# A final projection and gate computed in two passes with Strassen's seven quarter products

### Which function is being tuned?

```python
# x: (2, 2048, 1024) fp32
xn = layernorm(x)
qkv = xn @ w_qkv.T + b_qkv              # 32 query heads, 8 key/value heads, 32 wide
ctx = attention(rope(q), rope(k), v)    # causal block-sparse mask, 64-wide blocks
s = ctx @ w_dense.T + b_dense           # 4096 x 1024 by 1024 x 1024
H = xn @ W.T + b                        # 4096 x 1024 by 1024 x 1024
z = xn @ A                              # rank 32
# routing: H and z @ LiMEs.T at every second token, each divided by its largest magnitude
# over all tokens, averaged, softmax over 8 experts, soft top 2, normalized: weights
p_mix = weights @ LiMEs
g = silu(H + (z * p_mix) @ Bmat * 0.5)
out = x + s * g
```

### What does the change do?

The finish becomes two passes over all tokens: the first computes the dense projection and stores it as `dense_parts`, the second computes the gate, multiplies and adds x. Each pass takes blocks of 256 tokens by 1024 columns as a 2 by 2 matrix product of quarters, and computes it with seven products in place of eight (the Winograd form of Strassen's scheme). The sums of weight quarters are made by POOL during the projection. The sums of the moving side are made by VectorE in the finish, from context and turned x that are now stored as fp32 and split into high and low parts there, for the next 512 tokens while the products of the present ones run. The products are combined by VectorE from the banks. Routing is no stage of its own: its steps are placed in single rounds of the first pass, one round being 256 tokens (`q` in the code, 16 a pass). The seven fp16 weight parts of the first pass are loaded during attention, those of the second pass are loaded over them as the first pass ends. The first group of heads, which was loaded beside routing, is loaded at the start of attention. The estimate of POOL's time in the program that orders the attention's work goes from 3800 to 1300.

```diff
-    xt_parts = nc.dram_tensor("xt_parts", [2, STEPS, P, KC * TG], F16).ap()
-    ctx_parts = nc.dram_tensor("ctx_parts", [2, GROUPS, NCH, P, TG], F16).ap()
-    w_parts = nc.dram_tensor("w_parts", [2 * KC, 2, P, D], F16).ap()
+    z_parts = nc.dram_tensor("z_parts", [RANK, B * S], F32).ap()
+    xt_parts = nc.dram_tensor("xt_parts", [STEPS, KC, P, TG], F32).ap()
+    ctx_parts = nc.dram_tensor("ctx_parts", [GROUPS, NCH, P, TG], F32).ap()
+    w_parts = nc.dram_tensor("w_parts", [2, PARTS, P, KU * 2 * OUTW], F16).ap()
+    dense_parts = nc.dram_tensor("dense_parts", [B * S, D], F32).ap()
...
-            route(nc, limes, stages, both, ident32, pair_odd, zstack, load_group, banks)
...
+            w_first = stage.enter_context(nc.sbuf_tensor("w_first", [P, PARTS, KU, 2, OUTW], F16))
+            w_first_loaded = stage.enter_context(nc.semaphore("w_first_loaded"))
+            def load_first_weights(eng):
+                for part in range(PARTS):
+                    eng.dma_start(w_first[:, part, :, :, :].rearrange("p u a d -> p (u a d)"),
+                                  w_parts[0, part]).then_inc(w_first_loaded, 16)
...
-            finish(nc, x, xt_parts, ctx_parts, w_parts, w_gate, xt_first, gate_loaded, xt_loaded, zstack, bstack,
-                   b_out, out, banks)
+            finish(nc, x, xt_parts, ctx_parts, z_parts, w_parts, dense_parts, w_first, w_first_loaded, limes, both,
+                   ident32, pair_odd, bstack, b_out, out, banks)
...
+                        made = SUMS0 + step_of(r, s) * 4
+                        if f == 2:
+                            pool.wait_ge(out_loaded, 32 * step_of(r, s) + 32)
+                            nc.gpsimd.tensor_tensor(sums[:, 0, :], quarters[:, 0, 1, :], quarters[:, 0, 0, :],
+                                                    ALU.subtract).then_inc(sums_done, 1)
...
+                nc.scalar.activation(xt_f32[k % 2][:, :], TURN[k % 2][:, :], ACT.Copy)
...
+                        if 2 <= f < 2 + PARTS:
+                            j = f - 2
+                            at = (s * PARTS + j) % 2
+                            if j == 0:
+                                act.wait_ge(out_loaded, 32 * step_of(r, s) + 32)
+                            if j >= 3:
+                                act.wait_ge(sums_done, SUMS0 + step_of(r, s) * 4 + j - 2)
+                            act.wait_ge(out_stored[at], OUT_STORED0 + 16 * out_before(r, s, j))
+                            nc.scalar.activation(out_half[at][:, 0, :], OUT_PARTS[j][1], ACT.Copy,
+                                                 scale=WS).then_inc(out_hi_done, 1)
...
-                nc.gpsimd.tensor_tensor(c_hi[k][:, :], context[k][:, :], total[k][:, :], ALU.mult)
-                nc.gpsimd.tensor_tensor(scaled[:, :], context[k][:, :], total[k][:, :], ALU.mult).then_inc(scaled_done, 1)
-                pool.wait_ge(scaled_done, n)
-                nc.gpsimd.tensor_tensor(c_lo[k][:, :], scaled[:, :], c_hi[k][:, :],
-                                        ALU.subtract).then_inc(c_lo_done, 1)
+                nc.gpsimd.tensor_tensor(scaled[k][:, :], context[k][:, :], total[k][:, :], ALU.mult).then_inc(scaled_done, 1)
...
+    QUADS = 2 * STEPS
+    TILES = 4
+    NTOK = B * NT
+    A11, A12, A22, S1, S2, S3, S4 = range(PARTS)
+    W11, W21, W22, T4, T1, T2, T3 = range(PARTS)
+    PRODUCTS = ((S1, T1), (S3, T3), (A11, W11), (S2, T2), (A12, W21), (A22, T4), (S4, W22))
+    RAWS, SUMS, INS = 2, 2, 3
+    C11, C22, C21, C12 = range(TILES)
+    E_AT, F_AT, U_AT, C22_AT, C21_AT, C12_AT = range(1, 7)
...
+            def load_raw(g, k):
+                n = g * KU + k
+                if n >= RAWS:
+                    sp.wait_ge(lo_done, 3 * (n - RAWS) + 3)
+                i = step_of(g)
+                src = (xt_parts[i, k:KC:KU] if stage_of(g) else ctx_parts[2 * k + i // NCH:GROUPS:2 * KU, i % NCH])
+                sp.dma_start(raw[n % RAWS][:, :, :], src.rearrange("j p t -> p j t")).then_inc(raw_loaded[n % RAWS], 16)
...
+            def store(q, n):
+                act.wait_ge(result_done, TILES * q + n + 1)
+                to = o_v if is_gate(q) else d_v
+                act.dma_start(to[row_tile(q, half_of(n))][:, col_of(n) * OUTW:(col_of(n) + 1) * OUTW],
+                              result[n][:, :]).then_inc(stored[n], 16)
+            def high(g, k):
+                n = g * KU + k
+                to = mats[g % 2][0]
+                act.wait_ge(raw_loaded[n % RAWS], 16 * (n // RAWS + 1))
+                if k == 0 and g >= 2:
+                    act.wait_ge(multiplied, products(2 * (g - 2) + 1))
+                nc.scalar.activation(to[:, k, A11, :], raw[n % RAWS][:, 0, 0:HT], ACT.Copy).then_inc(hi_done, 1)
+                nc.scalar.activation(to[:, k, A12:A22 + 1, :], raw[n % RAWS][:, 1, :].rearrange("p (a t) -> p a t", a=2),
+                                     ACT.Copy).then_inc(hi_done, 1)
+            def high_sums(g, k):
+                n = g * KU + k
+                act.wait_ge(sums_done, 4 * n + 4)
+                nc.scalar.activation(mats[g % 2][0][:, k, S1:S4 + 1, :], sums[n % SUMS][:, :, :],
+                                     ACT.Copy).then_inc(hi_done, 1)
+            def gate(q, n):
+                act.wait_ge(combined, 6 * q + {C22: C22_AT, C21: C21_AT, C12: C12_AT}[n])
+                nc.scalar.activation(tile[n][:, :], tile[n][:, :], ACT.Silu).then_inc(gate_done, 1)
...
+            for k in range(KU):
+                high(0, k)
+                high_sums(0, k)
+            for q in range(2 * QUADS):
+                more = q // 2 + 1 < 2 * STEPS
+                g, k = q // 2 + 1, 2 * (q % 2)
+                scale = SCALES[is_gate(q)]
+                if more:
+                    high(g, k)
+                if is_gate(q - 1):
+                    gate(q - 1, C12)
+                if q:
+                    store(q - 1, C22)
+                    store(q - 1, C21)
+                act.wait_ge(multiplied, products(q, 1))
+                if q:
+                    act.wait_ge(combined, 6 * (q - 1) + E_AT)
+                nc.scalar.activation(s5[:, :], SB5[q % 2][:, :], ACT.Copy, scale=scale).then_inc(copied, 1)
+                if more:
+                    high_sums(g, k)
+                    high(g, k + 1)
+                if q:
+                    store(q - 1, C12)
+                act.wait_ge(multiplied, products(q, 3))
+                if q:
+                    act.wait_ge(combined, 6 * (q - 1) + U_AT)
+                nc.scalar.activation(s1[:, :], SB1[:, :], ACT.Copy, scale=scale).then_inc(copied, 1)
+                if more:
+                    high_sums(g, k + 1)
...
+                act.wait_ge(multiplied, products(q, 5))
+                if q:
+                    act.wait_ge(result_done, TILES * (q - 1) + C11 + 1)
+                if is_gate(q):
+                    nc.scalar.activation(tile[C11][:, :], SB1[:, :], ACT.Silu, scale=scale).then_inc(first_out, 1)
+                    gate(q, C22)
+                else:
+                    nc.scalar.activation(tile[C11][:, :], SB1[:, :], ACT.Copy, scale=scale).then_inc(first_out, 1)
+                if i is not None:
+                    toks = slice(i * TG, (i + 1) * TG)
+                    act.wait_ge(zp_done, i + 1)
+                    nc.scalar.activation(zstack[0:RANK, toks], zp[i % 2], ACT.Copy).then_inc(hi_copied, 1)
+                    nc.scalar.activation(zstack[2 * RANK:3 * RANK, toks], zp[i % 2], ACT.Copy).then_inc(hi_copied, 1)
+                store(q, C11)
+                if is_gate(q):
+                    gate(q, C21)
+            gate(2 * QUADS - 1, C12)
...
+            def add_up(g, k):
+                n = g * KU + k
+                a11, a21 = raw[n % RAWS][:, 0, 0:HT], raw[n % RAWS][:, 0, HT:TG]
+                a12, a22 = raw[n % RAWS][:, 1, 0:HT], raw[n % RAWS][:, 1, HT:TG]
+                to = sums[n % SUMS]
+                dve.wait_ge(raw_loaded[n % RAWS], 16 * (n // RAWS + 1))
+                nc.vector.tensor_tensor(to[:, 0, :], a21, a22, ALU.add).then_inc(sums_done, 1)
+                nc.vector.tensor_tensor(to[:, 2, :], a11, a21, ALU.subtract).then_inc(sums_done, 1)
+                dve.wait_ge(sums_done, 4 * n + 1)
+                nc.vector.tensor_tensor(to[:, 1, :], to[:, 0, :], a11, ALU.subtract).then_inc(sums_done, 1)
+                dve.wait_ge(sums_done, 4 * n + 3)
+                nc.vector.tensor_tensor(to[:, 3, :], a12, to[:, 1, :], ALU.subtract).then_inc(sums_done, 1)
+            def low(g, k):
+                n = g * KU + k
+                hi, lo = mats[g % 2]
+                dve.wait_ge(hi_done, 3 * n + 1)
+                nc.vector.tensor_tensor(lo[:, k, A11, :], raw[n % RAWS][:, 0, 0:HT], hi[:, k, A11, :],
+                                        ALU.subtract).then_inc(lo_done, 1)
+                dve.wait_ge(hi_done, 3 * n + 2)
+                nc.vector.tensor_tensor(lo[:, k, A12:A22 + 1, :], raw[n % RAWS][:, 1, :].rearrange("p (a t) -> p a t", a=2),
```

(170 more changed lines are left out.)

660 lines of the change are left out of this document (310 added, 350 removed).

### What does the profiler show before the change?

How to read it: one execution, slowest core, us unless ns; L and a number is a source line. 1 busy time by engine, 2 the same in 40 slices (tenths; PEclk the granted TensorE clock), 3 DMA queues, 4 the chain that set the end, 5 groups by cost and what they waited for, 6 DMA issues and landing times. The chain is left out here.

```text
span 3074.8 us, 65582 instructions
## 1 busy us (share of the span) xinstructions
PE 2919.7 (95%) x21567; PEld 1384.3 (45%) x21567; DVE 1755.4 (57%) x3009; ACT 1285.4 (42%) x2886; POOL 1595.9 (52%) x682
## 2 busy tenths in 40 slices
PE   5999999868999999999999999999999999999999
PEld 3555555423444444444444444444444444444444
DVE  6767767666767766766767677677666011111111
ACT  3222222225656666656666566666566000000000
POOL 1222222206878878878878788788788111111111
PEclk9999999959999999999999999999999999999999
DMA  8333332324201220222022112211220522221400
GB/s 261 131 130 131 131 132 101 108 30 119 42 19 31 41 45 7 43 42 41 12 42 41 27 23 41 45 17 33 42 41 12 215 106 108 107 106 62 152 25 31
DMA packets 137257, 221.06 MB, mean 72 GB/s; under 512 B 15041, under 2 KB 97089, under 8 KB 132738
## 3 DMA queue, kind: packets, MB, share of 16 engines
q1 hardware_dynamic: 123138, 183.69, 22.8%
q10 hardware_dynamic: 13824, 33.56, 3.0%
HBM read 131.46 MB, written 85.46 MB: 71 GB/s over the span
## 5 line engine op out<-in xcount | busy, mean ns | idle before, releaser
L1434 DVE TENSOR_REDUCE partial<-bank 128x1 f32<-128x512 f32 (+4 forms) x1817 | 1103.2, 662 | 434.2 <-PE bank L1529 432.0
L1397 ACT ACTIVATE probs<-bank 128x512 f32<-128x512 f32 (+6 forms) x2368 | 992.4, 489 | 570.2 <-PE bank L1550 555.4
L1354 POOL TENSOR_TENSOR added<-probs 128x2048 f32<-128x2048 f32 (+1 forms) x192 | 644.5, 3357 | 271.9 <-ACT probs L1397 141.9
L1550 PE MATMUL bank<-q_stack,k_stack 97*128 97x512 f16 (+6 forms) x2368 | 695.5, 329 | 24.2 <-issue 22.7
L1529 PE MATMUL bank<-k_stack,q_stack 96*128 96x512 f16 (+4 forms) x2633 | 651.6, 316 | 8.8 <-POOL k_stack L1317 7.5
L1358 POOL TENSOR_TENSOR added<-added,probs 128x2048 f32<-128x2048 f32 (+1 forms) x144 | 495.6, 3442 | 14.8 <-ACT probs L1397 7.3
L1561 PE MATMUL bank<-probs,v_slot 128*32 128x512 f32 (+6 forms) x4736 | 480.9, 489 | 9.4 <-issue 6.4
L1728 POOL TENSOR_TENSOR result<-gated,xres 128x512 f32<-128x512 f32 x64 | 81.0, 1265 | 604.7 <-DVE gated L1774 604.7
L1767 DVE SCALAR_TENSOR_TENSOR dense<-bank,bias 128x512 f32<-128x512 f32 x64 | 44.3, 692 | 596.6 <-PE bank L1808 596.6
L688 POOL TENSOR_TENSOR rotated<-by_cos,by_sin 128x512 f32<-128x512 f32 x80 | 136.7, 1709 | 461.9 <-DVE by_sin L906 461.9
L1550 PEld LDWEIGHTS bank<-q_stack,k_stack 97*128 97x128 f16 x2368 | 225.0, 98 | 308.2 <-ACT probs L1397 105.5
(11 more groups left out here) (139 smaller groups left out, 2939.8 us busy)
## 6 DMA issues: line engine op xcount, KB each, us to landing
q_stack<-q_parts SPq DMA_DIRECT2D x102, 256.0 KB, 9.4
xin<-x ACTq DMA_DIRECT2D x32, 512.0 KB, 7.1
ct<-ctx_parts SPq DMA_DIRECT2D x16, 1024.0 KB, 11.6
xres<-x SPq DMA_DIRECT2D x8, 2048.0 KB, 15.2
out<-result ACTq DMA_DIRECT2D x64, 256.0 KB, 2.1
xt_parts<-xt_hi SPq DMA_DIRECT2D x8, 1024.0 KB, 7.3
xt_parts<-xt_lo SPq DMA_DIRECT2D x8, 1024.0 KB, 10.2
out_raw<-w_out SPq DMA_DIRECT2D x32, 256.0 KB, 2.6
```

Source lines behind the costliest of these rows:

```text
L1354: nc.gpsimd.tensor_tensor(dst, of(members[0]), of(m), ALU.add).then_inc(units_added, 1)
L1397: nc.scalar.activation(probs[PROB_SLOT[unit]][:, h, 0:BLK * n], SCOREB[SCORE_SLOT[k]][:, 0:BLK * n], ACT.Exp, scale=SM_SCALE).then_inc(pro ...
L1434: nc.vector.tensor_reduce(dst, src, AX.X, ALU.max).then_inc(max_read, 1)
L1550: last = nc.tensor.matmul(o, a, b, start=(m == 0), stop=(m == len(mms) - 1), skip_group_check=True)
```

### What were the times without the change?

| | |
|---|---|
| Time, median of 3 runs | 3077.69 us (3077.1 to 3079.48) |
| The profiled execution | 3076.93 us, span 3074.8 us |
| PE busy | 2919.7 us (95%) |
| DVE busy | 1755.4 us (57%) |
| ACT busy | 1285.4 us (42%) |
| POOL busy | 1595.9 us (52%) |
| Mean granted TensorE clock | 0.974 of full speed |
| DMA | 221.06 MB, mean 72 GB/s |

### What did the forecast say?

TensorE was taken to bound the stages that change. From 3078 us, - 83 - 29 + 9 + 21 + 20 + 5 - 5 gave 3016; as some added waits may hide, it was put at 3010, range 2975 to 3045.

### Faster or slower?

The kernel needs nearly the same time, 0.37% less.

The changed kernel takes 3066.38 us in the median (3057.94 to 3070.59, six runs), the one before beside it 3076.86 us. The ratio is 0.9963, with a 95% interval of 0.995 to 0.9976: faster, by 0.4%. The profiled execution took 3070.59 us, its span is 3068.8 us and its mean granted clock 0.961 of full speed (0.974 before).

What follows compares the result with a forecast made beforehand.

Steps and rivals of the forecast that it cites:

- The saving: In the finish, 2752 matmuls in place of 3136: the 384 that go, at 0.2157 us each, are worth 83 us.
- the term for stalls in the second pass: Finish, second pass: ScalarE's store of the last tile delays the fifth product's copy, 1 to 1.5 us a round, 20 us.
- The gap between projection and attention: Memset and first load start where routing did; load 14 us, attention starts near 631 in place of 661, 29 us less.
- Routing's small matmuls inside the first pass: Routing's small matmuls (9.03 and 8.78 us at a reduced clock) come back inside the finish's first pass, some 9 us.
- The start of the finish: Loading context, sums and splits before the first product: 18 us later, and 3 us more at the lower clock.
- The projection: The projection's added copies and weight pieces cost 5 us.
- Attention: Attention loses two of three POOL operations at each chunk's end: 5 us less.

### Why was the prediction wrong?

The prediction was 3010 us, between 2975 and 3045; the kernel took 3066.38, on the forecast side of no change, but with a gain of 10 us for one of 67.

**The main cause: in the second pass of the finish TensorE loses 71 us, 47 of them in waits for one sum of VectorE and about 24 at the lower clock behind these waits, which gives most of Strassen's saving back.** The saving was read rightly: the finish has 384 matmuls of 0.2157 us fewer, 83 us, and in the first pass TensorE has no recorded wait behind its first product: 309.3 us for 1344 products of 0.2157 us (289.9 us), 16 routing groups of 0.97 us (15.5 us) and 4 us at the start. The second pass has 1408 matmuls, 303.7 us, and takes 382.2: 47.0 us of waits, about 24 us (fourteen times 1.7) of matmuls at a granted clock of 0.58 behind them, and 7.2 us from the last matmul to the end of the span, which took 5.4 in the kernel before.

The waits come from the order of ScalarE's work, together with the preparation of the next tokens. In every round, 256 tokens by 1024 columns, the store of the last tile of the round before stands ahead of the copy that the sum needs, and that tile passes VectorE and POOL first. VectorE in turn has the sums and low parts for later tokens to make ahead of that tile. With nothing but this store moved behind the copy, the kernel took 3019.43 us, 47 us less; thirteen rounds fell from 24.0 to 20.3 us in the mean, the wait from 3.25 to 0.57 us in the round looked at, and the clock there stayed at 1.00. And where the store stands as it was, but no tokens are prepared, in the last round but one, a round takes 19.00 us without a wait. That the amount of VectorE's work, or the loads, set the pace is ruled out by the kernel with the store moved: both are the same, and the round is 3.7 us shorter. The first round of the pass, 25.3 us, is another matter: it is as long with the store moved, and its inputs land late. The Trainium skill, page "PSUM — Partial Sum Buffer", section "Engine vs sequencer instructions", says that the queue of ScalarE is strictly first in, first out; the trace agrees, with a copy whose bank was full at 2719.7 us made at 2724.20, right behind the store.

**The step that failed** is the term for stalls in the second pass. The mechanism was named as it is, ScalarE's store that waits for VectorE's product and POOL's addition, ahead of the copy; but it was sized at 1 to 1.5 us a round, 20 us in all, and it measured 5.0 us a round in thirteen rounds (24.0 against 19.0 of matmuls), 71 us with the first round. Two things were missing. One is how late the last tile comes: with the preparation in VectorE's queue its product begins 9.67 us into the round, without it 5.99, and the copy is made at 12.25 us or at 8.57, where the wait for the copy's sum is 3.25 us or none. A part of this lateness stands at the head of a round, where ScalarE stores two tiles before it copies s5, the first bank of the round: VectorE then waits 1.50 us for ScalarE's split of its sums. What this part costs was not tried by itself; with only the later store moved, s5 is still copied 4.89 us into the round, and the wait is 0.57 us. The other thing is the clock: a wait of 3.25 us drops it, which adds half as much again; a wait of 0.57 us, in the kernel with the store moved, does not.

**Point by point, the rest:**

- The gap between projection and attention was forecast to shrink by 29 us; it shrank by 24.6 (58.8 to 34.2 us). The load of the first group, now in the open, took 17.7 us (642.19 to 659.85) and not 14.
- Routing's small matmuls inside the first pass were put at 9 us, about half of the 17.8 us that they take at a granted clock of 0.77 in the kernel before. They cost 15.5, in a pass whose granted clock is 0.99. The rest of routing hides, as forecast.
- The start of the finish was put at 18 us of preparation and 3 us at the lower clock; the first product comes 19.8 us behind the first instruction, and 4 us of the first pass are neither products nor routing. Nearly right.
- The projection was put at 5 us and costs 23.3 in the profiled execution, and 18 to 19 in three runs that changed later stages only. Without the fp32 copies of x the kernel's first projection matmul came 9.4 us earlier (35.32 against 44.73): ScalarE has two buffers for them, and waits 7.16 us for a store to free one. Between the first and the last projection matmul lie 9 to 14 us more than before. About 6 of them are longer waits for VectorE's queue; the cause is open. With 24 of VectorE's 56 low parts of the weights cut to 32 columns the stretch took 575.3 us, against 576.5 to 580.9 without the cut: no gain beyond the scatter, but VectorE was relieved of 12 us only.
- Attention was put at 5 us less and takes 31.1 less. Put back into the changed kernel, two POOL operations a chunk cost 83 us (3149.86 us); with the old order in their absence the kernel took 3047.67 us. So the operations were worth 48 to 89 us of attention, by the order, and the new order made for them costs 17 us. The 52% of POOL over the span is a mean: in attention of the kernel before it was busy for four fifths of the time, and TensorE waited 28.9 us for its sums.

By stage, on the spans: the forecast had +5, -29, -5 and -33 us for projection, gap, attention and finish, -62 in all; measured were +23.3, -24.6, -31.1 and +26.4, -6.0 in all. The 56 us between them are 18 in the projection, 4 in the gap and 59 in the finish (some 50 of them the second pass, 9 its start and the routing), less 26 that attention gave beyond the forecast. That attention's gain beyond the forecast made up for the projection's miss was luck.

### What carries over to other kernels?

Where a change takes work off the engine that is the limit, lay out one round of the others beside it, each engine's queue in its order, and look for an instruction that waits for a longer chain than the one behind it needs: in this kernel the store of a finished result belonged behind the copy that a next product waits for. Count what a recurring wait does to TensorE's clock with the wait itself. Before a few us of one stage are given a cause, compare the stage in runs that leave it alone: here the projection scattered by 4.4 us, and a seeming gain of 5.6 us was mostly that. And an order that a program makes from estimated durations has to be measured again when an estimate changes, even when the new figure is the truer one: here 1300 in place of 3800 cost 17 us.

### What did the runs show that was not expected?

How much attention hangs on short POOL operations: 128 of 1.26 us, 161 us of POOL's time in all, two at the end of each chunk, moved the kernel by 83 us when they were put back under the new order, though TensorE is the busier engine there (782 of 800 us, POOL 594, between 700 and 1500 us of the changed kernel).

VectorE's subtraction of 512 columns from SBUF takes 0.68 us alone and 1.76 us beside POOL. The timeline of the changed kernel, first a round in which the two meet, then the same operation with POOL idle:

```profile
2715.05 1.31 POOL L1723 TENSOR_TENSOR result<-tile,shared 128x512 f32<-128x512 f32 x1 [3.01 <-DVE tile L1869]
2715.16 1.76 DVE L1855 TENSOR_TENSOR mats<-quarters,mats 128x512 f16<-128x512 f32 x1
...
2725.83 0.68 DVE L1855 TENSOR_TENSOR mats<-quarters,mats 128x512 f16<-128x512 f32 x1
```

The end of the slow one lies 0.56 us behind POOL's end (2716.92 against 2716.36), as if it had begun there. The Trainium skill, page "SBUF — State Buffer", section "Who interferes with whom", puts it as an exclusive lock on a port pair that VectorE and GpSimd share; the trace agrees. All 56 low parts of the weights in the projection take as long, 1750 to 1764 ns; that was so for most before as well (a mean of 1738 ns), and 24 more of them came with the change. Cut from 512 to 32 columns, such an operation still took 1254 ns in the mean: one that began at 110.18 us ended at 111.44, where POOL's ended at 111.39.
